# A graph layer with a mixture-of-experts FFN on one core: the columns of h made by transposing transfers instead of TensorE, and an earlier routing

## The diff under test

The columns no longer come from PE and ACT. SP issues a transposing DMA for each tile, straight into a column buffer: for shared tiles from `h_scratch` in memory (`load_shared`), for routed tiles from the gathered rows in SBUF (`load_routed`). There are six column buffers instead of four, each with a semaphore `ht_in` on which PE waits. The transposes, ACT's copy, their PSUM bank and the signals between them are gone, and POOL's gather waits for the transfer that reads its slot, of which there are four.

The logits run five tiles ahead instead of three, the routing is done after tile 10's second product (`ROUTE_TILE` is 12), and the list comes after first(13); the softmax's weights are stored there too. In group 2 of the S stage the slots for `adj_t` and its parts are three instead of two; its loops are written out. The first FFN product starts behind the last turned weights that it uses, in PSUM banks that are free by then, and the norms of the last tokens are moved behind the first tiles on DVE. The scale of the shared expert is loaded once instead of once a tile, the base rows are loaded by ACT's queue. PE's FFN code is written out without loops, and it reads a tile's expert once, within the second product ahead of it.

```diff
-RING = 4
...
+RING = 6
 AHEAD = RING - 1
...
+ROUTE_TILE = 12
...
+        at_end = work[:, 4 * HL:8 * HL].bitcast(F32).rearrange("p (b n) -> p b n", b=3)
+        hl_end = work[:, 0:4 * HL].rearrange("p (b h n) -> p b h n", b=3, h=2)
...
-        ht = [work[:, 8192:9216], work[:, 9216:10240], zf[:, 4 * D:5 * D].bitcast(F16), zf[:, 5 * D:6 * D].bitcast(F16)]
-        hrow = work[:, 10240:12288].rearrange("p (b n) -> p b n", b=2)
+        ht = [zf[:, r * D:(r + 1) * D].bitcast(F16) for r in range(4)] + [work[:, 10240:11264], work[:, 11264:12288]]
...
-        hslot = [hb[:, 0, :], hb[:, 1, :], hrow[:, 0, :], hrow[:, 1, :]]
+        hslot = [hb[:, 0, :], hb[:, 1, :], work[:, 8192:9216], work[:, 9216:10240]]
...
-        ps_ht = bank[6][:, :].bitcast(F16)
-        ps_h = [[bank[0], bank[1]], [bank[2], bank[3]]]
-        ps_y = [bank[4], bank[5]]
+        ps_h = [[bank[4], bank[5]], [bank[0], bank[1]]]
+        ps_y = [bank[2], bank[3]]
...
                 for s in range(STEPS):
-                    if not (first and s < 2):
+                    j = STEPS * (m - g * NT // STEPS) + s
+                    if g == 2:
+                        sp.wait_ge(atlo_ok, 2 * NT + j - 2 if j >= 3 else 2 * NT - (j == 0))
+                    elif not (first and s < 2):
                         sp.wait_ge(atlo_ok, STEPS * m + s - 1)
-                    j = STEPS * (m - g * NT // STEPS) + s
-                    sp.dma_start(at[:, s % 2, 0:nc_],
+                    sp.dma_start(at_end[:, j % 3, :] if g == 2 else at[:, s % 2, 0:nc_],
                                  adjt_j[ds(j, 1), :, c0:c0 + nc_].rearrange("a p n -> (a p) n")
-                                 ).then_inc(at_loaded[s % 2], 16)
+                                 ).then_inc(at_end_loaded[j % 3] if g == 2 else at_loaded[s % 2], 16)
...
+            def columns_of(n):
+                return ht[n % RING].rearrange("p (k t) -> p k t", t=P)
+
+            def load_shared(n):
+
+                if n >= RING:
+                    sp.wait_ge(m1_ok, n - RING + 1)
+                    sp.wait_ge(r_ok, n - RING + 1)
+                elif n >= 4:
+                    sp.wait_ge(tr_ok, 2 * CHUNKS - EARLY_CHUNKS // 2)
+                else:
+                    sp.wait_ge(p2_step, 2 * NT + 2 * n + 2)
+                sp.wait_ge(h_stored[n % 2], 16 * (n // 2) + 16)
+                sp.dma_start(columns_of(n), h_dram[n * P:(n + 1) * P, :], transpose=True).then_inc(ht_in[n % RING], 16)
+
+            def load_routed(n):
+                sp.wait_ge(hrow_got[n % SLOTS], 16 * ((n - NT) // SLOTS) + 16)
+                sp.wait_ge(m1_ok, n - RING + 1)
+                sp.dma_start(columns_of(n), hslot[n % SLOTS], transpose=True).then_inc(ht_in[n % RING], 16)
+
+            for g in range(2):
                 m0 = g * NT // STEPS
                 macro(g, m0, g == 0)
                 with sp.Fori(m0 + 1, m0 + NT // STEPS) as m:
                     macro(g, m, False)
+            for m in range(IDLE, MACROS - 1):
+                macro(2, m, False)
+            for n in range(2):
+                load_shared(n)
+            macro(2, MACROS - 1, False)
...
+            for n in range(2, RING):
+                load_shared(n)
 
             sp.wait_ge(s2_stored[1], 64)
+            sp.dma_start(s2bc[:, 1, :], s2_dram[0:1, :].to_broadcast([P, D])).then_inc(s2_in[1], 16)
             sp.wait_ge(x1_stored, 16 * NT // 2)
-            for b in range(2):
-                load_base(b, b)
-            def next_shared(n, b):
-                sp.wait_ge(tr2_ok, n - 1)
-                load_shared(n, b)
-
-            def next_base(n, b, i):
-                sp.wait_ge(y_stored[b], 16 * i)
-                load_base(n, b)
-
-            for n in range(2, AHEAD + 3):
-                next_shared(n, n % 2)
-            with sp.Fori(1, (NT - AHEAD - 1) // 2) as i:
-                for b in range(2):
-                    next_shared(2 * i + b + AHEAD + 1, b)
-                    next_base(2 * i + b, b, i)
-            for n in range(NT - AHEAD - 1, NT):
-                next_base(n, n % 2, n // 2)
-
+            for n in range(2):
+                sp.dma_start(base_t[:, n, 0:D], x1_dram[n * P:(n + 1) * P, :]).then_inc(base_in[n], 16)
...
+            for n in range(RING, NT):
+                load_shared(n)
+            for n in range(NT, NT + 3):
+                load_routed(n)
...
+            def load_scale(n, b):
+                u = sp.value_load(unit[0:1, ds(n, 1)], min_val=0, max_val=UNITS - 1)
+                sp.wait_ge(y_ok, n - 1)
+                sp.dma_start(s2bc[:, b, :], s2_dram[ds(u, 1), :].to_broadcast([P, D])).then_inc(s2_in[b], 16)
+
+            for n in range(NT, TILES - 1):
+                if n + 3 < TILES:
+                    load_routed(n + 3)
+                load_scale(n, n % 2)
...
             def gather_h(n):
 
                 if n >= NT + SLOTS:
-                    pool_wait(tr2_ok, n - SLOTS + 1)
-                elif n >= NT + 2:
-                    pool_wait(tr2_ok, n - 3)
+                    pool_wait(ht_in[(n - SLOTS) % RING], 16 * ((n - SLOTS) // RING) + 16)
...
-            def columns(n, r, used):
-
-                act.wait_ge(tr2_ok, n + 1)
-                if used is not None:
-                    act.wait_ge(m1_ok, used)
-                nc.scalar.activation(ht[r], ps_ht, ACT.Copy).then_inc(ht_ok, 1)
...
+            def store_gate():
+                act.wait_ge(gate_ok, 1)
+                act.dma_start(base_dram[0:N, D:D + 1].rearrange("(t p) a -> p (t a)", p=P), gate,
+                              allow_slow_non_contiguous=True).then_inc(gate_stored, 16)
+
+            def next_base(n, b):
+                act.wait_ge(y_stored[b], 8 * (n - b))
+                act.dma_start(base_t[:, b, 0:D], x1_t[:, ds(n, 1), :].rearrange("p a d -> p (a d)")
+                              ).then_inc(base_in[b], 16)
...
-            columns(0, 0, None)
-            shared_tile(0, 0, [(1, 1, None)])
-            shared_tile(1, 1, [(2, 2, None), (3, 3, None)])
-            shared_tile(2, 2, [(4, 0, 1), (5, 1, 2)])
-            shared_tile(3, 3, [(6, 2, 3)])
...
+            shared_tile(0, 0, [], [(route, 0), (norm_parts, 0, 12)])
+            turn_s2(2, 2 * CHUNKS)
             norm_parts(1, 12)
...
+            shared_tile(1, 1, [2], [(route, 1), (norm_parts, 2, 12)])
+            norm_parts(0, 14)
+            shared_tile(2, 0, [4], [(route, 3), (norm_parts, 1, 14)])
+            shared_tile(3, 1, [6], [(route, 5), (norm_parts, 2, 14)])
+            shared_tile(4, 0, [8], [(route, 7)])
+            shared_tile(5, 1, [10], [(route, 9)])
+            with dve.Fori(3, ROUTE_TILE // 2 - 1) as i:
+                for b in range(2):
+                    shared_tile(2 * i + b, b, [2 * i + b + AHEAD])
+            shared_tile(ROUTE_TILE - 2, 0, [NT - 1])
...
-            def rows_to_columns(n, r, shared):
-                if shared:
-                    pe.wait_ge(hrow_in[r % 2], slot_count(n, r % 2) + 16)
-                    rows = hrow[:, r % 2, :]
-                else:
-                    pe.wait_ge(hrow_got[r], (n - NT - r) * 4 + 16)
-                    rows = hslot[r]
-                if not (isinstance(n, int) and n == 0):
-                    pe.wait_ge(ht_ok, n)
-                for k in range(2 * DB):
-                    last = nc.tensor.transpose(ps_ht[:, k * P:(k + 1) * P], rows[:, k * P:(k + 1) * P], ident[:, :])
-                last.then_inc(tr2_ok, 1)
-
-            def first_product(n, r, lead, u):
-                b = r % 2
-                pe.wait_ge(ht_ok, n + 1)
-                if lead >= 2:
+            def columns_in(n):
+                pe.wait_ge(ht_in[n % RING], 16 * (n // RING) + 16)
+
+            def first_product(n, u):
+
+                b = n % 2
+                columns_in(n)
+                if n >= 2:
...
+                    if f == FB // 4 and ahead is not None:
+                        nxt = load_unit(ahead)
...
+            pe.wait_ge(x1_ok, Y_GROUPS[2][0])
+            pe.wait_ge(wt_ok, SHARED_CHUNKS)
+            first_product(0, 0)
+            pe.wait_ge(r3_ok, 1)
             pe.wait_ge(wt_ok, 2 * CHUNKS)
-
-            def shared_first(n, r):
-                first_product(n, r, min(n, 2) if isinstance(n, int) else 2, 0)
-
-            def shared_second(n, r):
-                second_product(n, r % 2, min(n, 2) if isinstance(n, int) else 2, 0)
-
-
-            rows_to_columns(0, 0, True)
+            logits(0)
             pe.wait_ge(x1_ok, NT - 2)
-            shared_first(0, 0)
-            pe.wait_ge(r3_ok, 1)
+            first_product(1, 0)
+            logits(1)
             pe.wait_ge(x1_ok, NT)
-            rows_to_columns(1, 1, True)
-            for n in range(1, RING):
-                shared_first(n, n)
-                logits(2 * n - 2, (2 * n - 2) % RING)
-                rows_to_columns(2 * n, 0, True)
-                shared_second(n - 1, n - 1)
-                logits(2 * n - 1, (2 * n - 1) % RING)
```

(43 more changed lines are left out.)

229 lines of the change are left out of this document (105 added, 124 removed).

## The program it belongs to

```python
def reference(x, adj, shared_w1, shared_w2, expert_w1, expert_w2, router_w, gamma, beta):
    # graph layer; x goes in through a layer norm, Coefficient2 and A are both adj
    S = adjacent_mat((adj + adj.T) * 0.5)       # + identity, scaled by degree**-0.5 on both sides
    x = x + (adj @ S) @ _layernorm(x)
    # FFN on the layer norm of the new x, with gamma and beta
    h = layernorm(x) * gamma + beta
    sw1, sw2 = _bit_quant(shared_w1), _bit_quant(shared_w2)      # ternary weights times a scale a row
    shared_out = silu(h @ sw1.T) @ sw2.T
    probs = softmax(h @ router_w.T)
    top_prob, top_idx = max(probs), argmax(probs)                # one expert of eight for each token
    routed_out = top_prob * (silu(h @ ew1[top_idx].T) @ ew2[top_idx].T)
    return x + shared_out + routed_out
```

## The kernel as it stood

| | us |
|---|---|
| median of 3 runs | 772.48 (767.37 to 779.72) |
| profiled execution | 780.22 |
| its span, first to last instruction | 778.6 |
| PE busy | 689.7 (89%) |
| DVE busy | 489.4 (63%) |
| ACT busy | 426.8 (55%) |
| POOL busy | 200.9 (26%) |

### One profiled run, no edit

The page is one execution under the profiler, slowest core; times in us unless marked ns, Lnnn a source line. Parts: engine busy times, 40 slices in busy tenths (PEclk is TensorE's granted clock), DMA queues, the critical chain, the costliest instruction groups (busy, mean ns, idle before and its releaser), DMA issues.

```text
span 778.6 us, 17405 instructions
## 1 busy us (share of the span) xinstructions
PE 689.7 (89%) x5625; PEld 405.8 (52%) x5626; DVE 489.4 (63%) x1071; ACT 426.8 (55%) x764; POOL 200.9 (26%) x195
## 2 busy tenths in 40 slices
PE   0899989999899999998777598999888999999996
PEld 0344434445445545444333576777665666666663
DVE  4878947656655566898787677656743444544444
ACT  2666648869967667764567353443342344344342
POOL 1223300000000000666665245300203333333322
PEclk9999999999999999999999799999999999999998
DMA  9999915638977777775655543453363433333331
GB/s 352 417 415 422 383 62 166 190 102 238 239 257 250 270 269 240 213 217 198 223 194 167 191 138 107 163 169 129 107 113 119 119 123 108 103 118 119 115 110 38
DMA packets 70371, 149.39 MB, mean 192 GB/s; under 512 B 23598, under 2 KB 23598, under 8 KB 66224
## 3 DMA queue, kind: packets, MB, share of 16 engines
q1 hardware_dynamic: 56576, 119.31, 46.4%
q0 software_dynamic: 6960, 20.99, 8.4%
q10 hardware_dynamic: 6784, 8.42, 3.2%
HBM read 127.69 MB, written 19.16 MB: 189 GB/s over the span
## 4 chain that ended last, share of the span: by engine, by line
PE 42%; DVE 14%; DMA 12%; issue 11%; ACT 11%; another core or an unknown queue 8%; DVEq 1%; ACTq 1%; SPq 0%; POOL 0%; POOLq 0%
PE bank L1496 10%; PE bank L1520 8%; PE bank L1354 7%; PE bank L1356 7%; PE bank L1355 7%; DMA region<-in_adj_t 5%; DMA work<-in_w 4%; ACT work L859 3%; ACT junk L722 3%; DVE work L1066 2%; DVE work L1132 1%; DMA work<-in_adj_t 1%; PE bank L1483 1%; ACT region L734 1%
## 5 line engine op out<-in xcount | busy, mean ns | idle before, releaser
L1520 PE MATMUL bank<-region,work 128*128 (+1 forms) x624 | 141.9, 381 | 9.8 <-issue 6.5
L1496 PE MATMUL bank<-work,region 128*128 128x128 f16 x1984 | 124.1, 222 | 13.9 <-ACT work L850 10.4
L1496 PEld LDWEIGHTS bank<-work,region 128*128 (+1 forms) x1984 | 114.3, 98 | 27.7 <-issue 18.5
L1354 PE MATMUL bank<-zreg,work 128*128 (+1 forms) x256 | 98.5, 385 | 17.0 <-DVE work L1132 13.6
L850 ACT ACTIVATE work<-bank 128x1024 f16<-128x1024 f16 x31 | 31.7, 1023 | 146.6 <-PE bank L1483 75.0
L1214 DVE SCALAR_TENSOR_TENSOR work<-work 128x512 f16<-128x512 f32 x78 | 57.0, 732 | 75.3 <-ACT work L863 65.2
L1520 PEld LDWEIGHTS bank<-region,work 128*128 128x128 f16 x624 | 58.7, 98 | 78.7 <-issue 11.5
L1355 PE MATMUL bank<-zreg,work 128*128 (+1 forms) x256 | 98.3, 384 | 0.0
L1356 PE MATMUL bank<-zreg,work 128*128 (+1 forms) x256 | 98.1, 383 | 0.0
L1354 PE MATMUL bank<-region,work 128*128 128x512 f16 (+1 forms) x192 | 74.1, 386 | 22.8 <-DVE region L979 22.8
L1204 DVE TENSOR_TENSOR work<-bank,s 128x512 f32<-128x512 f32 x78 | 50.2, 685 | 64.4 <-remote 37.7
(11 more groups left out here) (163 smaller groups left out, 1055.3 us busy)
## 6 DMA issues: line engine op xcount, KB each, us to landing
work<-in_w SPq DMA_DIRECT2D x62, 512.0 KB, 4.1
region<-in_adj SPq DMA_DIRECT2D x16, 1024.0 KB, 10.8
region<-in_adj_t SPq DMA_DIRECT2D x16, 1024.0 KB, 7.6
work<-in_adj_t SPq DMA_DIRECT2D x32, 384.0 KB, 4.2
zreg<-s_scratch SPq DMA_DIRECT2D x39, 256.0 KB
xb<-in_w SPq DMA_DIRECT2D x10, 512.0 KB, 4.1
zreg<-in_x SPq DMA_DIRECT2D x4, 1024.0 KB, 9.8
h_scratch<-hb POOLq DMA_DIRECT2D x16, 256.0 KB, 4.1
```

Source lines behind the costliest of these rows:

```text
L1354: nc.tensor.matmul(dst, a_hi, b_hi, start=start, stop=False, skip_group_check=True)
L1496: last = nc.tensor.matmul(ps_h[b][f // 4][:, (f % 4) * P:(f % 4 + 1) * P], w, ht[r][:, c:c + P], start=(f % 4 == 0 and d == 0 and h == 0), ...
L1520: last = nc.tensor.matmul(ps_y[b][:, :].rearrange("p (d c) -> p d c", d=DB), h1hl[:, b, h, f * P:(f + 1) * P], w, start=(f == 0 and h == 0 ...
```

## On the chip

Change in run time: -5.5%.

| | before | after |
|---|---|---|
| median, us | 776.9 (10 runs, 767.37 to 781.06) | 731.58 (10 runs, 727.77 to 732.96) |
| ratio | | 0.9452 (0.9417 to 0.9486) |
| profiled execution, us | 780.22 | 732.38 |
| span, us | 778.6 | 730.8 |
| PE busy, us | 689.7 (89%) | 662.6 (91%) |

What follows compares the result with a forecast made beforehand. TensorE's work plus its gaps was taken as the bound; terms of -2.5, -9, -10 and -31.2 sum to -52.7 us, of which a little over 50 came off the 772.5 median, giving 722 us, range 706 to 752.

Steps and rivals of the forecast that it cites:

- Part 1: Last S group, a third slot for adj_t: shorter ACT waits for adj_t, -2.5 us, ends -6.0 and +2.5.
- Part 3: FFN tiles 6 to 16: no transposes and earlier routing take 84.1 us to 74.1, -10; 2 to 5 return on failure.
- part 2: Start of the FFN, last S product to tile 6: 61.0 us becomes 52, -9, ends -15 and -2.
- part 4: Routed tiles 16 to 38: 22 turns at 7.03 us plus 2.5 make 157.2, -31.2, ends -36 and -11.
- the late signal: Routed tiles: DVE starts up to 2.24 us late after the first product; expected to stay and fit in 2.7 us spare.
- the floor of 7.03: Routed turn without transposes and logits: first product 3.57 us plus second 3.46, read at shared tile 7.
- the rival of the exceeded slack: Routed tiles: DVE's lateness exceeds the spare time, 0.75 us lost a turn, 16.5 given back, 738 us; chance 0.16.
- the jam: Tile 18's turn takes 13.55 us instead of 8.56, PE getting matmuls in small pieces; half, 2.5 us, expected to remain.
- Turns of 8.5 that stay: Routed tiles: something unseen holds the turn at 8.5 us, no gain there, 751 us; chance 0.12.
- transfers as the bound: FFN: transposing transfers through one queue set the pace, slower, about 800 us at 9.3 each; chance 0.06.
- Starved issue: PE's longer unrolled program lacks instructions at five places instead of half once, +22 us, 744 us; chance 0.10.
- rival (5): First routed tile still waits for list and gathers, costing 2 to 5 us, spread 704 to 732; chance 0.56 shared with forecast.

## Review

### Why the prediction was right, and where not

The sign and the size held; the time came out at 731.6, in the range, 9.6 over the 722. Parts 1 and 3 came within 0.5 us, part 2 was mis-sized, and part 4 came near with a wrong step behind it.

**Where the 9.6 are.** About half is in the terms (52.7 forecast, 47.8 measured between the profiles). The rest is the frame: the forecast was taken off a median of three runs, 772.5, that lies 4.4 under the median of ten, 776.9. Off the profiled execution the same terms gave 727.5.

**Part 1** (-2.5) held in size: the last S group is 3.2 us shorter between its first and last product, and the two-slot run gives 2.7 of it back. The ends of single profiles are a weaker measure, as they move with where the group starts (358.9 to 362.2 in the profiles with three slots).

**Part 2** (-9) was mis-sized: -6.7. The order of steps came as laid out, with the waits for the first lows and for the route of tile 4, but that wait ended at 34.1 us behind the last S product instead of 33. What I had not laid out is that the norm ahead of that route waits 3.15 us for POOL, which is still at work on tiles 12 and 13. And the second product behind the wait of 5.0 ran at the lower clock, 1.2 GHz (first row; the granted clock, 0.50, stands in the second, ahead of DMA share and GB/s) and took 1.4 longer than the usual 3.61:

```profile
458.31 5.00 PE L1536 MATMUL bank<-region,work 128*128 128x512 f16 x16
```

```profile
459.00:460.00 1.00, 1.00 (x4) 0.33 (x3) 0.93 (x5) 0.91 (x3) 0.00 (x0) 0.50 0.17 64
```

Together that is the missing 2.3, to 0.2. Moving one norm part took this wait away and left a shorter one two routes later (2.08), with a second product of 5.30 behind it.

**The transfers** are hidden as forecast. A transposing issue still takes about 1.25 us of SP, and no product of the changed kernel waits for one. The rule of the Trainium skill on TensorE transposes (page "VectorE: DVE Perf Modes", section "Rules for kernel authors") doesn't decide here. By the 1309 ns a block in the Trainium skill (same page, section "The three transpose paths") the eight blocks of a tile would take an estimated 10.5 us; the trace has turns of 7.03 with a transposed tile in each. The Trainium skill, page "Advanced Engine Details and Errata", section "X-Bar Transpose (TRN2)", says that transposing DMAs on this chip are as fast as plain ones. The trace agrees: 3.1 us to landing in the earlier trace rows, where plain loads of the same 256 KB in that trace took 3.8 (rows of h) and 4.1 (base).

**Part 3** (-10) held, -10.5, with less cover than I had. Before, three products stood between the list and tile 16 and not one. Now the finished list (DVE at 535.6) is 16.3 us ahead of that tile, not 21, and the chain behind the list took 14 us in the run with late routing, not some 10. My 2 to 5 us for a failure agree with the 5 estimated there for the old place of the list; the 12 us measured are for a later one.

**Part 4** (-31.2) came to -28.1, and here the size hides a wrong step. I costed one register read less at nothing and put the gain on transposes, copy and slack, with the late signal staying. With the two reads kept, all else as changed, the part gives 19.3 (188.4 - 169.1). Without the change of the reads the forecast would have missed by 12 us. That the size came near is in part luck: the floor of 7.03 was taken from shared turns, where no read stands. Measured from the changed kernel, transposes and copy are worth 10.4 and the second read with its place 8.8, each by itself, and 11.9 exist only where both are present. The late signal didn't stay: outside the jam DVE starts about 0.4 us behind the product's end (tile 27: end 638.50, DVE 638.92). So the rival of the exceeded slack lost its ground, not only its price. The 3.1 us missing against the forecast are the jam: I counted half, all 5 us came back, and the reordered gathers recover 3.6.

**The other rivals.** Turns of 8.5 that stay, and transfers as the bound, did not come. Starved issue came at one place only, the known one. The 704 of rival (5) comes from no sum; the low end was 706.

What stays open is the path by which the starts on DVE and ACT are held up. In the steady part of these runs they are late mostly where PE transposes stand behind the first product and POOL's run of issues has begun ahead of its end, with two reads and, in fewer tiles or by less, with one. So the reads may act by shifting the products against POOL's run. No run held that position fixed, so this is an inference.

### What to carry to other kernels

Before a wait is put down to the work that ends it, take away the small instructions between the two big ones. Here one register read less, and the other moved, was worth nearly as much as the eight transposes that stood beside it, and their meeting more than either. A transfer that replaces engine work costs latency instead, so what feeds it has to be ready that much earlier. And frame a forecast by the execution that the terms were read from, not by a median of three.

### What the runs showed of the hardware

- Two register reads a tile on PE, between the products, cost 0.4 us a turn over one read within the second product (169.1 against 160.3 in 22 turns).
- With transposes and two reads on PE, ACT's copy started about 3 us behind the end of the transposes (641.6 to 644.76) where POOL's run of three indirect issues had begun 0.7 us ahead of them, and 0.1 behind it where the run began 1.1 after. With one issue a turn it was 0.7 at most from tile 20 on.
- A run of seven indirect issues on POOL (566 to 576) goes with 5 us in which PE gets its matmuls in small pieces; with the gathers reordered into shorter runs 3.6 of them were gone.
- At a DMA share of 0.71, with three indirect transfers, a scale load and a transposing one in each turn of 7.03 us, PE was busy for 109.98 of 110 us.
- After PE had stood still for 5.0 us, its granted clock was 0.50 between 458 and 461 us, and a second product took 5.00 us instead of 3.61.
